# Value lag, ring of probability rows and latent row order in three attention stages

### What does this kernel compute?

```python
x = x + _layernorm(_L0_attn_ref(_layernorm(x), Wqkv, Wout))      # clipped
x = x + _layernorm(_L0_ffn_ref(_layernorm(x), ...))              # latent attention, experts
x = x + _layernorm(_L1_attn_ref(_layernorm(x), w_qkv))           # plain
x = x + _layernorm(_L1_ffn_ref(_layernorm(x), ...))

# inside, per head:
scores = clip(q @ k.T * SCALE, -10, 10); attn = softmax(scores + causal)   # L0_attn, DK = 8
att = softmax(where(mask, q @ k.T / sqrt(64), -inf)); y = att @ v          # latent, k and v from 16 latent columns
att = softmax(where(causal, q @ k.T * scale, -inf)); out = att @ v         # L1_attn, DK = 8
```

### What was edited?

PLAG goes from 2 to 3 rows in the clipped stage. The ring goes from four rows to six in all three; its two new rows lie in `pr_buf`. In the latent stage TensorE's order in a row becomes score, score, max, value, max, where it was score, max, score, max, value; and ScalarE copies a finished half of the output before the first exponential of the row, where it did so after it.

```diff
-            PLAG, PRING = 2, 4
+            PLAG, PRING = (3 if clip else 2), 6
@@
-            assert NQ % PRING == 0
+            assert NQ * ROWS_P % PRING == 0
@@
             elif latent:
-                ROW_ORDER = (("score", 0), ("max", 0), ("score", 1), ("max", 1), ("value", 0))
+                ROW_ORDER = (("score", 0), ("score", 1), ("max", 0), ("value", 0), ("max", 1))
@@
+            RING_ROWS = 4
+
             def units(i, g, j, cnt=1):

-                at = ((ROWS_P * i + g) % PRING) * QUAD + j
-                return ring[:, at:at + cnt, :]
+                row = (ROWS_P * i + g) % PRING
+                if row < RING_ROWS:
+                    return ring[:, row * QUAD + j:row * QUAD + j + cnt, :]
+                at = (row - RING_ROWS) * QUAD + j
+                return pr_buf[:, at:at + cnt, :]
@@
+                    def copies(b, i, g, last):
+                        if g == PLAG and last != 0:
+                            copy_output(b, i - 1, 1)
+                        if g == A_ROWS + PLAG:
+                            copy_output(b, i, 0)
@@
                                 act.wait_ge(s_s, EXPS * n + t + 1 + BASE)
+                                if latent and e == 0:
+                                    copies(b, i, g, last)
                                 if e == 0:
                                     act.wait_ge(s_pv, ROWS_P * n + g + 1 + (g - PRING == A_ROWS - 1) + BASE)
                                 nc.scalar.activation(units(i, g, WIDE * e, WIDE), ps[:, bank:bank + WIDE, :],
                                                      ACT.Exp, scale=scale).then_inc(s_e, 1)
-                                if has_max and e == 0:
-                                    if g == PLAG and last != 0:
-                                        copy_output(b, i - 1, 1)
-                                    if g == A_ROWS + PLAG:
-                                        copy_output(b, i, 0)
+                                if has_max and not latent and e == 0:
+                                    copies(b, i, g, last)
```

### What did one profiled run look like?

One profiled execution on the slowest core, in us unless ns is written; L12 is line 12 of the kernel. 1 busy time (PEld: TensorE's weight loads), 2 busy tenths in 40 slices (PEclk: granted clock), 3 DMA queues, 4 the chain that ended last, 5 costly groups with the idle time before them and its releaser, 6 DMA issues. The chain is left out here.

```text
span 1876.3 us, 36620 instructions
## 1 busy us (share of the span) xinstructions
PE 1630.2 (87%) x12310; PEld 690.4 (37%) x12310; DVE 1291.2 (69%) x2458; ACT 1142.2 (61%) x1788; POOL 661.2 (35%) x1223
## 2 busy tenths in 40 slices
PE   5888887687799999999999888998579999999787
PEld 3321112143344344343443374554333333333233
DVE  6677778677577777767775045666579999999164
ACT  6699999544045555555555443331708888888655
POOL 6455556576313122232231100111702333333373
PEclk9799999889989999999999998899889999999997
DMA  8632325257313132232320230000532222222201
GB/s 238 142 66 52 67 51 130 65 120 172 69 39 72 42 70 52 43 79 42 65 56 14 88 115 1 0 0 1 165 76 41 54 51 55 52 52 69 50 24 45
DMA packets 92081, 125.99 MB, mean 67 GB/s; under 512 B 24534, under 2 KB 64086, under 8 KB 91687
## 3 DMA queue, kind: packets, MB, share of 16 engines
q1 hardware_dynamic: 89814, 121.30, 27.8%
q10 hardware_dynamic: 2096, 2.47, 0.4%
HBM read 76.03 MB, written 47.58 MB: 66 GB/s over the span
## 5 line engine op out<-in xcount | busy, mean ns | idle before, releaser
L1052 ACT ACTIVATE q_buf<-ps 128x1024 f32<-128x1024 f32 (+1 forms) x1152 | 863.9, 821 | 387.0 <-PE ps L932 380.0
L1164 DVE TENSOR_REDUCE o_sb<-ps 128x1 f32<-128x512 f32 (+3 forms) x864 | 706.8, 863 | 184.7 <-PE ps L963 177.2
L1117 POOL TENSOR_SCALAR_AFFINE_SELECT q_buf<-q_buf 128x256 f32<-128x256 f32 x768 | 364.5, 499 | 720.3 <-ACT q_buf L1052 585.0
L984 PE MATMUL ps<-q_buf,v_buf 128*9 128x512 f32 (+7 forms) x4608 | 464.4, 498 | 59.9 <-POOL q_buf L1117 55.4
L932 PE MATMUL ps<-q_buf,k_buf 49*128 49x512 f32 (+3 forms) x1536 | 311.3, 505 | 0.0
L932 PE MATMUL ps<-q_buf 48*128 48x512 bf16 (+7 forms) x1536 | 263.8, 333 | 15.2 <-ACT q_buf L1052 7.0
L1224 DVE TENSOR_SCALAR q_buf<-q_buf 128x1024 f32<-128x1024 f32 x288 | 217.8, 764 | 59.2 <-ACT q_buf L1052 53.8
L984 PEld LDWEIGHTS ps<-q_buf,v_buf 128*9 128x9 f32 (+1 forms) x4608 | 95.5, 96 | 260.5 <-issue 161.7
L932 PEld LDWEIGHTS ps<-q_buf,k_buf 49*128 49x128 f32 x1536 | 133.6, 187 | 119.3 <-ACT q_buf L1052 53.7
L932 PEld LDWEIGHTS ps<-q_buf 48*128 48x128 bf16 (+1 forms) x1536 | 78.5, 94 | 240.4 <-ACT q_buf L1052 178.5
L963 PE MATMUL ps<-k_buf,q_buf 48*128 48x512 bf16 (+3 forms) x768 | 119.9, 328 | 11.0 <-DVE o_sb L1164 7.2
(11 more groups left out here) (179 smaller groups left out, 1566.7 us busy)
## 6 DMA issues: line engine op xcount, KB each, us to landing
q_buf<-qm_d SPq DMA_DIRECT2D x32, 384.0 KB, 6.9
qm_d<-pr_buf SPq DMA_DIRECT2D x80, 128.0 KB, 2.4
o_d<-pr_buf SPq DMA_DIRECT2D x16, 512.0 KB, 2.7
q_buf<-o_d SPq DMA_DIRECT2D x8, 1024.0 KB, 5.0
q_d<-q_buf SPq DMA_DIRECT2D x48, 128.0 KB, 2.1
k_d<-q_buf SPq DMA_DIRECT2D x48, 128.0 KB, 1.9
k_buf<-km_d SPq DMA_DIRECT2D x32, 192.0 KB, 6.7
q_buf<-q_d SPq DMA_DIRECT2D x60, 96.0 KB
```

Of the source, the lines that this page charges most:

```text
L984: mm = nc.tensor.matmul(ps[VW * j:VW * j + V_ROWS_OUT, o_bank + half % O_BUFS, lo * P:(lo + nq) * P], v, units(i, r, j)[:, 0, off * P:(off ...
L1052: nc.scalar.activation(units(i, g, WIDE * e, WIDE), ps[:, bank:bank + WIDE, :], ACT.Exp, scale=scale).then_inc(s_e, 1)
L1117: nc.gpsimd.affine_select(out=blk, in_=blk, compare_op=ALU.is_ge, fill=0.0, base=0, pattern=[[0, 2], [1, P]], channel_multiplier=-1)\
L1164: nc.vector.tensor_reduce(to, sc, AX_X, ALU.max).then_inc(s_mr, 1)
```

### How long did it take before?

| | us |
|---|---|
| median of 3 executions | 1858.84 |
| lowest, highest | 1858.11, 1877.55 |
| profiled execution, its span | 1877.99, 1876.3 |
| TensorE busy | 1630.2 |
| VectorE busy | 1291.2 |
| ScalarE busy | 1142.2 |
| GpSimd busy | 661.2 |

### What did the forecast say?

The prediction took ScalarE's exponentials to set the first attention's pace and TensorE to be busy 78 of 80 us in the latent one. 1858.8 less 20 us for the first, 0 for the others, gave 1839 us, 8 in 10 between 1827 and 1858.

### Faster or slower?

The kernel now needs 3.0% less time.

| | before | changed |
|---|---|---|
| median (4 executions each), us | 1868.19 | 1814.85 |
| lowest to highest, us | 1858.11 to 1883.12 | 1808.75 to 1817.84 |
| ratio, 95% interval | | 0.9704 [0.9618, 0.979] |
| span of the profiled execution, us | 1876.3 | 1814.6 |
| clipped attention, us | 293.8 | 271.8 |

The kernel became 3% faster, more than the forecast. A stage is counted here from the start of its first exponential to the start of its last one, which the view of one line gives for each kernel. The medians lie 53.3 us apart, the two profiled spans 61.7, as the profiled execution before was one of the longer ones. Of the 61.7 us, 22.0 lie in the clipped stage, 37.1 in the latent one, 0.7 in the last and 1.9 in all the rest. The latent stage, to which the forecast gave nothing, brought most.

The account below looks back on a forecast made before the run.

Parts of the forecast that it names:

- The direction: Whole kernel: faster, 1839 us from 1858.8; chance 0.54 of faster by over 1%, 0.08 of slower by over 1%.
- the clipped stage: First attention: value rows issued one row later end TensorE's waits for GpSimd's triangle; exponentials 292 to 269 us, 20 us taken.
- the term of the latent stage: Latent attention: TensorE busy 78 of 80 us, idle waits short, so 0, between 6 us less and 8 us more.
- The copy: Latent attention: copying the half before the exponential only keeps the earlier value row from waiting for its bank; no separate size.
- The last attention: Last attention: only the ring grows, and nothing waited for a ring row there, so 0.
- The strongest way to the other side: Latent attention: VectorE answers late around the value row between maxima, 0.25 us in 144 rows, 36 us; whole 1875 us.

### Why was the prediction wrong?

It forecast 1839 us, with a range from 1827; the kernel took 1814.85. The direction and the clipped stage were right. The step that failed is the term of the latent stage, which was put at 0, between 6 us less and 8 us more. **The main cause of the measured gain is the latent stage's new row order: together with the copy that goes with it, it shortened that stage by 37.1 us, from 529.0 to 491.9, against 22.0 us in the clipped stage.** With the lag and the ring alone, and order and copy as before, the kernel ran at a ratio of 0.9889, its clipped stage took 271.7 us and its latent stage 529.7.

**The failed step: little idle time was read as little waiting.** The forecast took TensorE's 78 of 80 us busy, and 5.4 us of idle time in 400, for a stage that the new order could not shorten. It left out 4.3 us more of idle time, ahead of the causal masks of the maxima, but these would not have changed the reading: the hold was for the most part inside the busy time. Before the change the latent row was score, maxima, score, maxima, value, where a max step is a pair of matmul groups into two of three PSUM banks; a score unit (one score step) between two pairs took 1.125 us from start to next start. When VectorE's reductions were cut to a quarter of their columns ("short maxima" below), with the order as before and TensorE's work unchanged, that unit took 0.867 us, and, with the copy moved ahead in both, the stage went from 525.4 to 488.8 us. So VectorE held TensorE 0.26 us in the mean row. The second pair needs a bank that VectorE's first reduction of the first pair frees. In one row before, the first pair started at 708.12 us, that reduction at 708.61, it ended at about 709.27, and the second pair's weights were loaded at 709.42: one score unit was too short to cover this.

The trace of before had the sign in another view: the weight loads of the maxima (L957 the masks, L963 the scores) waited 85.9 us in 560 to 960 us for VectorE's reductions (L1164). These are its lines:

```profile
PEld ps L957 <- DVE o_sb L1164: 54.6, 94, 0.9
...
PEld ps L963 <- DVE o_sb L1164: 31.3, 59, 1.0
```

The sum is no measure of the loss, since a load can wait while other matmuls run; after the change the same two lines still add up to 69.2 us (540 to 940 us). It says where to look: which start came late, against the same work elsewhere in the row. The Trainium skill, Perfetto Trace Analysis, section Tensor Engine Instruction (MATMUL, LD_WEIGHTS), says that a matmul's end in the profile is estimated from its size and not observed. This case agrees: in one row of the kernel before, the held score unit's record lasts 1.03 us and the next start comes 1.11 us after its own; with short maxima the record of such a unit lasts 1.02 us and the next start comes after 0.86.

**Where the 37 us come from.** The loop makes maxima in 131 of the 144 rows (the first 13 rows' worth is made ahead of it), and the mean row fell from 3.747 to 3.454 us; 0.293 x 131 = 38 us. Its parts:

- The score unit's hold is gone: 0.26 us, 34 us in all. Now a value row lies between the two pairs instead of a score unit. It is itself longer, and its start is 0.38 us after the pair's instead of 0.27, so VectorE's reduction is nearly covered in all rows but one of each item. The time from the first pair's start to the second's is alike in both orders, 1.40 and 1.44 us; the new order fills it with more work.
- A little of it comes back: the value row between the pairs takes 1.063 us, and 1.002 with short maxima in the same order; 0.06 us, 8 us in all. Most of it is one row of each item whose values have half as many columns as most: 1.02 us in place of 0.62, while most others lose about 0.01.
- A score unit that directly follows a value row took 0.965 us, one between two pairs with nothing to wait for 0.867. The new order has a pair between value and score, and two units take 1.736 us. That is 0.10 us a row, 13 us; with short maxima in both orders and the copy ahead in both, 10.6 us of difference were left (488.8 and 478.2). Why a score unit is longer there stays open. A reason that fits in part, but that no run here separated: in a row before, the score's weights behind a value row were loaded only 0.01 us before its first matmul (707.15 and 707.16), behind a pair 0.22 us before it (708.12 and 708.34). Against it as the whole reason, a pair directly behind a value row has its weights as late in the new order (674.39 and 674.40) and takes no longer for it, 0.275 us to the next start against 0.274. The Trainium skill, TensorE: Matmul & The Clock Gate, section The mechanism, says that a weight load overlaps running matmuls only where it goes to other rows of the array. The trace agrees: a value matmul uses all 128 rows and a matmul of scores or maxima 48 to 64 of one half, and the loads come 0.01 us ahead behind the former and 0.22 behind the latter.

The stage times, one profile each, give the same picture. With the copy ahead, the cut of VectorE's reductions took 36.6 us off the old order (525.4 to 488.8) and takes 13.7 off the new one (491.9 to 478.2). So the new order won 22.9 us of VectorE's hold and 10.6 us besides, and the copy's place is worth 4.3 in the old order: 37.8 us, from 529.7 to 491.9.

**The copy: right in kind, not priced.** The forecast said that copying the finished half before the exponential only keeps the earlier value row from waiting for its bank. That is what it does, and it is worth 16.7 us: in the new order with the copy behind the exponential the latent stage took 508.6 us, and the two value rows of an item that need the copied bank started about 1.0 us after the pair instead of 0.38. In the old order the copy's place moved the stage by only 4.3 us (529.7 to 525.4). So neither half of the latent change gave the 37 us alone: the order 21.1 us, the copy 4.3, both 37.8.

**The clipped stage: right in size.** The forecast gave it 20 us by bringing an exponential from 1.015 us towards 0.935, with the longer lag covering TensorE's waits for GpSimd. It measured 22.0 us, and ScalarE's idle time fell from 16.7 us in 200 to 4.3 in 220. One detail missed: the waits do not go, 22.7 us of them stay in 220 us, where 38.0 were in 200, but few of them still starve ScalarE. Lag and ring were changed together, so whether the larger ring is needed for this is not shown.

**The last attention: right.** Its ring grew and its order stayed; 368.3 us before, 367.6 after.

**The strongest way to the other side had the mechanism and the wrong sign.** It feared 0.25 us in each row from VectorE's late answer once a value row lay between the pairs. A late answer of 0.26 us a row was there already, between the pairs with a score unit; the change took most of it away and left 0.06 in the value row.

### What carries over to other kernels?

For an engine that works in program order, place the work so that the shortest stretch between two users of a scarce buffer becomes as long as it can: here one score unit lay between two pairs of maxima that share three banks, and now it is a value row. Look at the shortest piece that can come there, as the one short value row of each item is still held. Before you call an engine saturated, compare the start-to-start time of the same piece of work in its different places in the loop: 1.125 us between two pairs against 0.965 behind a value row, both to be read in the trace before, said more than 78 of 80 us busy. When an order moves one instruction earlier, move what frees its buffer with it: the copy ahead of the exponential was worth 16.7 us in the new order and about 4 in the old one.

### What did the runs show of the hardware?

TensorE's busy time hid most of a hold of 7% of a row (0.26 of 3.747 us) at 78 of 80 us busy. With the hold out of the way, the same fp32 score matmuls took 0.867 us a unit behind a pair of bf16 maxima, whose matmuls use 48 to 64 of the array's rows, and 0.965 us behind an fp32 value row, whose matmuls use all 128. A pair of maxima took as long behind a score unit as behind a value row, 0.274 and 0.275 us to the next start. What makes the difference was not separated.
